# A transformer layer on eight cores: the softmax normalisation in two halves, and the 64-wide Hadamard stage on two PSUM tiles

**Trace summary.** The page is one execution under the profiler, slowest core; times in us unless marked ns, Lnnn a source line. Parts: engine busy times, 40 slices in busy tenths (PEclk is TensorE's granted clock), DMA queues, the critical chain, the costliest instruction groups (busy, mean ns, idle before and its releaser), DMA issues.

```text
span 2435.9 us, 23855 instructions; the slowest of 8 cores (2429.6 to 2435.9 us)
## 1 busy us (share of the span) xinstructions
PE 2027.6 (83%) x8816; PEld 842.2 (35%) x8816; DVE 463.5 (19%) x721; ACT 524.2 (22%) x553; POOL 178.5 (7%) x287
## 2 busy tenths in 40 slices
PE   3877767865648739999999999999994799999991
PEld 1322222221112204444444444444441344444440
DVE  0122222222242140111111111111113200000005
ACT  0044444444522221111111111111113200000000
POOL 1000001110000000000000000000000000000004
PEclk9999988985558859999999999999997899999995
DMA  8321222320005424555555555555555444444433
GB/s 125 61 33 30 35 35 39 63 38 0 1 9 106 93 69 70 90 93 91 91 92 99 95 88 94 88 94 90 101 93 196 128 77 70 77 70 77 71 51 138
DMA packets 60096, 186.38 MB, mean 77 GB/s; under 512 B 5552, under 2 KB 13872, under 8 KB 57936
## 3 DMA queue, kind: packets, MB, share of 16 engines
q0 software_dynamic: 37968, 134.51, 35.2%
q1 hardware_dynamic: 21152, 47.19, 5.3%
q10 hardware_dynamic: 864, 3.15, 0.3%
HBM read 289.85 MB, written 29.36 MB: 131 GB/s over the span
## 4 chain that ended last, share of the span: by engine, by line
PE 77%; DVE 8%; ACT 7%; DMA 4%; issue 3%; DVEq 0%; ACTq 0%; POOL 0%; SPq 0%; POOLq 0%
PE pS L1002 18%; PE pA L1113 9%; PE pA L986 9%; PE pB L1113 9%; PE pB L986 9%; PE pA L396 4%; PE pB L567 3%; PE pS L595 2%; PE pA L830 2%; PE pA L473 2%; ACT esb L627 2%; DVE scrB L527 2%; ACT esb L632 1%; DMA wring<-wk 1%; DMA scrA<-zscratch 1%
## 5 line engine op out<-in xcount | busy, mean ns | idle before, releaser
L1002 PE MATMUL pS<-big,wring 128*128 128x512 bf16 x2048 | 452.5, 379 | 0.0
L1002 PEld LDWEIGHTS pS<-big,wring 128*128 128x128 bf16 x2048 | 200.4, 98 | 241.6
L986 PE MATMUL pA<-big,wring 128*128 128x512 bf16 x1024 | 228.3, 381 | 1.5 <-ACT big L929 1.5
L963 ACT CAST scrA<-pS 128x1024 bf16<-128x1024 f32 x64 | 64.8, 1012 | 761.6 <-PE pS L955 761.6
L986 PE MATMUL pB<-big,wring 128*128 128x512 bf16 x1024 | 226.2, 379 | 0.0
L1113 PE MATMUL pA<-big,wring 128*128 128x512 bf16 x1024 | 224.1, 381 | 2.5 <-ACT big L1081 2.5
L1113 PE MATMUL pB<-big,wring 128*128 128x512 bf16 x1024 | 222.4, 379 | 0.0
L595 PE MATMUL pS<-big,scrA 64*128 64x512 bf16 (+3 forms) x384 | 84.2, 396 | 80.3 <-ACT esb L627 34.9
L986 PEld LDWEIGHTS pA<-big,wring 128*128 128x128 bf16 x1024 | 100.6, 98 | 124.6 <-issue 5.2
L1113 PEld LDWEIGHTS pA<-big,wring 128*128 128x128 bf16 x1024 | 99.9, 98 | 126.3 <-issue 8.3
L986 PEld LDWEIGHTS pB<-big,wring 128*128 128x128 bf16 x1024 | 100.2, 98 | 120.8
(11 more groups left out here) (153 smaller groups left out, 1469.0 us busy)
## 6 DMA issues: line engine op xcount, KB each, us to landing
wring<-wu POOLq DMA_DIRECT2D x64, 512.0 KB, 5.1
wring<-wg POOLq DMA_DIRECT2D x64, 512.0 KB, 5.3
wring<-wd POOLq DMA_DIRECT2D x64, 512.0 KB, 5.1
wring<-wo POOLq DMA_DIRECT2D x32, 512.0 KB, 5.2
zscratch<-scrA SPq DMA_DIRECT2D x32, 512.0 KB, 6.6
wring<-wq POOLq DMA_DIRECT2D x16, 512.0 KB, 5.1
scrA<-zscratch SPq DMA_DIRECT2D x8, 1024.0 KB, 5.3
scrB<-zscratch SPq DMA_DIRECT2D x8, 1024.0 KB, 5.7
```

Of the source, the lines that this page charges most:

```text
L963: zev[m] = P.add("s", lambda s, _ps=psGz, _m=m: s.copy(out=zb6[:, (_m // 2 % 2) * 2 + (_m % 2), :], in_=_ps[:]), s_sc)
L986: i = t.matmul(_ps[:, nh * 512:(nh + 1) * 512], w3[:, k, :], b4[:, k, nh * 512:(nh + 1) * 512], start=(k == 0), stop=(k == 15))
L1002: i = t.matmul(_ps[:, nh * 512:(nh + 1) * 512], w3[:, k, :], b4[:, k, nh * 512:(nh + 1) * 512], start=(k == 0), stop=(k == 15))
```

**Starting point.**

- two timed runs: 2436.4 and 2483.06 us
- the profiled execution's time: 2437.46 us
- its span (slowest core): 2435.9 us
- PE busy: 2027.6 us (83%)
- DVE busy, ACT busy: 463.5 (19%), 524.2 (22%)
- PE busy, granted clock, 300 to 500 us (attention): 151.88 of 200 us, 0.90
- PE busy, granted clock, 500 to 703 us (attention, end): 122.79 of 203 us, 0.61
- PE busy, granted clock, 1880 to 1900 us (64-wide Hadamard): 11.03 of 20 us, 0.83
- PE busy, granted clock, 1900 to 1920 us (64-wide Hadamard): 13.11 of 20 us, 0.77

**Computes.**

```python
x = L0_attn_hidden_states                      # [4, 2048, 2048] f32
# attention: 32 heads of 64, 8 KV heads, causal within segments of 1024
scores = einsum('bqhd,bkhd->bhqk', q, k) / sqrt(64)
probs  = softmax(where(mask, scores, min))
x = layernorm(x + einsum('bhqk,bkhd->bqhd', probs, v) @ Wo.T)
# feed-forward, inner width 8192, with Walsh-Hadamard transforms
h = fwht(x * SU_ug) / 64
h = silu(h @ W_gate.T * (Wscale_gate*64)) * (h @ W_up.T * (Wscale_up*64))
h = fwht(h * SU_dp) / 64                       # over 8192 = 128 x 64
x = layernorm(x + h @ W_down.T * (Wscale_dp*64))
```

**Modification.** In the normalisation, the copy of the broadcast reciprocals is cut into two of 512 columns; the first waits for the first broadcast only and is followed by its multiply, then the second copy (now to partitions 64 to 127 of the same SBUF tile) and its multiply. In the 64-wide Hadamard loop each block of four vectors is done in two groups of two; each group uses pC (evicted by VectorE) and pD (evicted by ScalarE), and its matmuls wait for the evictions of the group before. The down-projection's first tile waits for pA's last reader and, quarter by quarter, for the vectors that it reads.

```diff
--- before.py
+++ after.py
@@ -523,17 +523,18 @@
                             recbf[_r][0:1, 512:1024],
                             start=True, stop=True, tile_position=(64, 64))
         bB = P.add("t", bcB, s_pe)
-        P.wait("v", s_pe, bB)
-        cp = P.add("v", lambda v, _p=pV: v.tensor_copy(
-            out=rbsb[0:64, 0:1024], in_=_p[64:128, 0:1024]), s_ve)
-        tl["copyA"] = cp
-        tl["copyB"] = cp
+        P.wait("v", s_pe, bA)
+        tl["copyA"] = P.add("v", lambda v, _p=pV: v.tensor_copy(
+            out=rbsb[0:64, 0:512], in_=_p[64:128, 0:512]), s_ve)
         P.add("v", lambda v, _q=qt, _c=qcc, _p=pV: v.tensor_tensor(
             out=b2[0:64, _q, _c], in0=_p[0:64, 0:512], in1=rbsb[0:64, 0:512],
             op=ALU.mult), s_ve)
+        P.wait("v", s_pe, bB)
+        tl["copyB"] = P.add("v", lambda v, _p=pV: v.tensor_copy(
+            out=rbsb[64:128, 512:1024], in_=_p[64:128, 512:1024]), s_ve)
         tl["mult"] = P.add("v", lambda v, _q=qt, _c=qcc, _p=pV: v.tensor_tensor(
             out=b2[64:128, _q, _c], in0=_p[0:64, 512:1024],
-            in1=rbsb[0:64, 512:1024], op=ALU.mult), s_ve)
+            in1=rbsb[64:128, 512:1024], op=ALU.mult), s_ve)
         if qt == 15 and qc == 0:
             wo0_state["on"] = True
             wo0_state["gate"] = tl["mult"]
@@ -1047,39 +1048,32 @@
         if j == 1:
             P.wait("y", s_ve, hevac[63])
         if j >= 2:
-            P.wait("y", s_pe, bh2[j - 2])
+            P.wait("y", s_pe, bh2[2 * (j - 2) + 1])
         brd[j] = P.add("y", lambda y, _j=j, _b=buf: y.dma_start(
             out=_b[:, :, :], in_=dz64[:, 4 * _j:4 * _j + 4, :]), s_bd[j % 2], 16)
         P.wait("t", s_bd[j % 2], brd[j])
         P.wait("t", s_pre, PRE_T)
-        if j >= 1:
-            P.wait("t", s_ve, bev[4 * (j - 1) + 1])
-        def h64a(t, _b=buf):
-            i = None
-            for vv, ps in ((0, pA), (1, pC)):
-                for (c0, c1) in [(0, 512), (512, 1024)]:
-                    i = t.matmul(ps[:, c0:c1], hadB, _b[:, vv, c0:c1],
-                                 start=True, stop=True)
-            return i
-        bh[j] = P.add("t", h64a, s_pe)
-        if j >= 1:
-            P.wait("t", s_sc, bev_s[4 * (j - 1) + 3])
-        def h64b(t, _b=buf):
-            i = None
-            for vv, ps in ((2, pB), (3, pD)):
-                for (c0, c1) in [(0, 512), (512, 1024)]:
-                    i = t.matmul(ps[:, c0:c1], hadB, _b[:, vv, c0:c1],
-                                 start=True, stop=True)
-            return i
-        bh2[j] = P.add("t", h64b, s_pe)
-        P.wait("v", s_pe, bh[j])
-        for vv, ps in ((0, pA), (1, pC)):
-            bev[4 * j + vv] = P.add("v", lambda v, _j=j, _vv=vv, _ps=ps: v.tensor_copy(
-                out=h2B(4 * _j + _vv), in_=_ps[:]), s_ve)
-        P.wait("s", s_pe, bh2[j])
-        for vv, ps in ((2, pB), (3, pD)):
-            bev_s[4 * j + vv] = P.add("s", lambda s, _j=j, _vv=vv, _ps=ps: s.copy(
-                out=h2B(4 * _j + _vv), in_=_ps[:]), s_sc)
+        for grp in range(2):
+            if j >= 1 or grp == 1:
+                P.wait("t", s_ve, bev[4 * j + 2 * (grp - 1)])
+                P.wait("t", s_sc, bev_s[4 * j + 2 * (grp - 1) + 1])
+
+            def h64g(t, _b=buf, _g=grp):
+                i = None
+                for vv, ps in ((2 * _g, pC), (2 * _g + 1, pD)):
+                    for (c0, c1) in [(0, 512), (512, 1024)]:
+                        i = t.matmul(ps[:, c0:c1], hadB, _b[:, vv, c0:c1],
+                                     start=True, stop=True)
+                return i
+            bh2[2 * j + grp] = P.add("t", h64g, s_pe)
+            P.wait("v", s_pe, bh2[2 * j + grp])
+            bev[4 * j + 2 * grp] = P.add(
+                "v", lambda v, _j=j, _g=grp: v.tensor_copy(
+                    out=h2B(4 * _j + 2 * _g), in_=pC[:]), s_ve)
+            P.wait("s", s_pe, bh2[2 * j + grp])
+            bev_s[4 * j + 2 * grp + 1] = P.add(
+                "s", lambda s, _j=j, _g=grp: s.copy(
+                    out=h2B(4 * _j + 2 * _g + 1), in_=pD[:]), s_sc)
         emit_loads()
 
     if stop_after == "ph6":
@@ -1096,13 +1090,17 @@
         if m < 16:
             psDn = pA if m % 2 == 0 else pB
             if m == 0:
-                P.wait("t", s_ve, bev[61])
-                P.wait("t", s_sc, bev_s[63])
+                P.wait("t", s_ve, hevac[62])
+            if m == 1:
+                P.wait("t", s_ve, hevac[63])
             if m >= 2:
                 P.wait("t", s_ve, r2_done[m - 2])
             for kq in range(4):
                 lab = f"wd{m}_{kq}"
                 P.wait("t", *g_target[lab])
+                if m == 0:
+                    P.wait("t", s_ve, bev[16 * kq + 14])
+                    P.wait("t", s_sc, bev_s[16 * kq + 15])
 
                 def dnmm(t, _lab=lab, _ps=psDn, _kq=kq):
                     w3 = ring_slot(_lab).rearrange("p (k j) -> p k j", k=16)
```

**After the run.** Run time went up by 1.6%.

The change made the kernel slower: the ratio of its time to that of the kernel before is 1.0163 (95% interval 1.0149 to 1.0177), or +40 us on 2437. The changed kernel's timed runs have a median of 2478.91 us.

A forecast was written before the change was run, and what follows sets the result against it. The prediction took matmuls waiting for PSUM evictions as the bound: attention 0, Hadamard loop +26 us, its end -2.5, summed as about +22. Expecting TensorE to keep the faster pace longer, it took +19: 2456 us, from 2437 to 2482.

The forecast's parts named there:

- the pace of the matmuls: 64-wide Hadamard loop: a group takes 2.55 or 3.4 us; halfway, 5.9 us a block, costs 26 us more over sixteen blocks.
- The split of the attention copy: Attention normalisation: 3.0 us instead of 2.8, begun 0.2 earlier; thirty-two times this sums to 0, give or take 5 us.
- the chain on VectorE: Attention normalisation: copying and two multiplies with their gaps, 2.8 us before; forecast 4 x 0.68 + 3 x 0.1 = 3.0 us.
- The end of the loop: Start of the down-projection: it no longer waits for the Hadamard loop's last evictions, 2.5 us given back.
- The loads hidden: 64-wide Hadamard loop: loads of the next blocks, now partly exposed, hide in the longer block; no separate cost given.
- The strongest way to the other side: Second multiplies 0.2 us earlier, Hadamard loop at faster pace, blocks already load-bound at nearly 5 us: 2430 us; no chance given.

**Why the prediction was wrong.**

The measured outcome is +1.63% (1.0149 to 1.0177), and its main cause is the 64-wide Hadamard loop, which went from 70.4 to 111.2 us because both groups of a block (four matmuls each, then one cast on VectorE beside one on ScalarE) now share pC and pD. That costs twice: about 18 us, give or take 3, because matmuls and evictions no longer overlap, and about 23 us because TensorE, with four matmuls in 3.52 us, does so little that its granted clock stays at 0.50. Filling the gaps with six useless matmuls a group brought the clock to 1.00 and the loop to 88.0 us; giving the second group pA and pB brought the loop to 74.5 us and the kernel to the time of before. Whether the loop would have kept a full clock that it started with is open; in the traces it always started at 0.50, behind the wait for its first load.

**The direction and the place were right.** The forecast was +19 us, 2456 us within 2437 to 2482, from the loop alone. The measured 2478.91 us lies in that range, near its upper end, but the change is twice the one forecast. With the loop's change alone the ratio was 1.0153 (1.0137 to 1.0169).

**The step that failed: the pace of the matmuls.** The forecast had 2.55 us for a group at the faster pace and 3.4 at the slower, took the mean of the two, 5.9 us a block of two groups and +26 us, and then went down to +19 because TensorE "waits more evenly" and may keep the faster pace longer. Measured were 3.52 us a group and 7.04 a block: every group ran at the slower pace. The two prices were nearly right (2.68 us with the extra matmuls, 3.52 without); each was some 0.12 short, as the gap from the cast to the next matmuls took 0.25 us and not 0.1, 4 us over 32 groups. With 6.8 a block the same sum would have given 16 x 2.55 = +41 us, less 2.5 at the loop's end, +38; the loop with its end measured +40.8. The block of before, taken as 4.25 us from two blocks, was 4.4 over the whole loop (70.4 / 16), which is 2 us the other way. The addition was off as well: 26 less 2.5 is 23.5 and not 22. The main error was to take the mix of paces of the kernel before for a given. Here the pace was an outcome of the change. Before, eight matmuls fell into 4.25 us and the clock held a mean of 0.84 in the loop; after, eight fall into 7.04, and the loop starts at the low level, behind a wait of 10.6 us for its first load, and never leaves it. The waits were indeed even, about 1.7 us before each group, and the clock stayed low.

The Trainium skill, page "TensorE: Matmul & The Clock Gate", section "What's actually happening", tells that a clock gate has two states, 1.2 and 2.4 GHz, and sets them by how busy TensorE has been recently. By that rule the trace agrees: 0.50 through the whole loop, 1.00 once the extra matmuls are there. Its section "HAM oscillation — how this bites in real kernels" describes a loop that falls back to the slow state in each of its waits for DMA; here the waits are for evictions, and the clock doesn't oscillate but stays at 0.50.

**The split of the attention copy, put at nothing: right.** The forecast was 3.0 us for the chain on VectorE instead of 2.8, starting 0.2 earlier; measured were 3.08 and 2.80, with the start 0.22 earlier. With the split alone the ratio was 1.0001 (0.9991 to 1.0011), so a cost of 1 or 2 us is neither shown nor excluded.

**The end of the loop: right.** The 2.5 us wait of the down-projection for the last evictions is gone. The first 4.9 us of the down-projection ran at a clock of 0.65 in both kernels, so no more was lost there than before, and the stage from its start to the end is as long as before within 1 us.

**The loads hidden: right.** The matmuls of the loop waited for no load after the first. The strongest way to the other side, a loop at the faster pace with blocks bound by their loads at nearly 5 us, did not come about: the pace was the slower one, and even at full clock, with the extra matmuls, a block took 5.36 us, two rounds of matmuls and then VectorE's cast.

**What to carry to other kernels.**

When a change makes TensorE alternate with its evictions instead of overlapping them, price the loop at the lower clock level first and ask what would bring it up; don't average the levels that the old loop showed. Freed PSUM tiles are worth having only if something gains from them: here taking pA and pB out of the loop bought 2.5 us at its end, and the loop with this end became 41 us longer all the same. Where a short stage must alternate, matmuls that do nothing, put in its gaps, show in one run how much of the loss is the clock.

**What was not expected of the hardware.**

- TensorE issued half of the time (four matmuls, 0.43 us apart, in 3.52 us), with gaps of only about 1.7 us before each group, and the granted clock stayed at 0.50 to 0.52 for 111 us on all eight cores. After the loop's first load no single wait was much longer than that.
- 192 useless matmuls made the kernel 24 us faster (2454.62 against 2478.91 us). The clock was at 0.50 in the loop's first 3.9 us, 0.79 in the next 4.0, and 1.00 after that.
- A cast from PSUM of 64x512 took 0.69 us where one of 64x1024 took 1.23, so halving it costs 0.15 us, and one more gap 0.11; the start 0.22 us earlier gave nearly all of it back.
